# Three weight tiles held in halves at the end of a masked product, and five changes of order

**Trace summary.** One profiled execution on the slowest core, in us unless ns is written; L12 is line 12 of the kernel. 1 busy time (PEld: TensorE's weight loads), 2 busy tenths in 40 slices (PEclk: granted clock), 3 DMA queues, 4 the chain that ended last, 5 costly groups with the idle time before them and its releaser, 6 DMA issues.

```text
span 718.0 us, 11583 instructions
## 1 busy us (share of the span) xinstructions
PE 687.0 (96%) x4714; PEld 498.1 (69%) x4714; DVE 554.3 (77%) x644; ACT 296.8 (41%) x409; POOL 112.7 (16%) x177
## 2 busy tenths in 40 slices
PE   1798899999999999999999999999999999999998
PEld 1343456888688888888888888888885444444544
DVE  5997778999899877677677767776789897595247
ACT  4998977887434432323232323233355132100000
POOL 0000000004003212311321232122010111111200
PEclk9999999999999999999999999999999999999999
DMA  8999998999929999999999999998872989999971
GB/s 363 415 420 421 420 422 343 423 420 316 211 45 192 212 211 203 165 171 194 157 167 174 197 159 162 172 195 145 152 152 46 177 163 183 211 190 230 172 153 59
DMA packets 49963, 161.23 MB, mean 225 GB/s; under 512 B 4216, under 2 KB 4472, under 8 KB 41464
## 3 DMA queue, kind: packets, MB, share of 16 engines
q0 software_dynamic: 38528, 88.09, 67.8%
q1 hardware_dynamic: 11376, 72.41, 24.6%
q10 hardware_dynamic: 8, 0.00, 0.0%
HBM read 246.47 MB, written 2.10 MB: 346 GB/s over the span
## 4 chain that ended last, share of the span: by engine, by line
PE 72%; DVE 12%; DMA 9%; ACT 4%; issue 3%; DVEq 0%; POOL 0%; SPq 0%; ACTq 0%
PE bank L577 39%; PE bank L658 15%; PE bank L520 9%; DMA raw<-in_ctx 5%; PE bank L457 2%; PE bank L523 2%; DMA ring_odd<-in_up 2%; DMA down_scale<-in_down_s 1%; ACT q L762 1%; PE bank L674 1%; PE bank L450 1%; DVE hid_a L1363 1%; DMA X<-in_x 1%; DVE ring L1435 1%; DVE xs L1283 1%
## 5 line engine op out<-in xcount | busy, mean ns | idle before, releaser
L577 PE MATMUL bank<-xc,ring 128*128 128x256 f16 x2016 | 222.7, 273 | 0.2 <-DVE quad L1320 0.2
L577 PEld LDWEIGHTS bank<-xc,ring 128*128 128x128 f16 x2016 | 197.2, 98 | 23.8 <-issue 1.0
L577 PE MATMUL bank<-xc,ring_odd 128*128 128x256 f16 x1024 | 113.9, 273 | 0.8 <-ACT quad L932 0.8
L577 PEld LDWEIGHTS bank<-xc,ring_odd 128*128 128x128 f16 x1024 | 100.1, 98 | 12.6 <-issue 1.1
L457 PE MATMUL bank<-conv,xt 128*128 128x512 f16 x256 | 59.5, 387 | 10.8 <-DVE conv L1089 9.1
L762 ACT ACTIVATE q<-raw,small 128x2048 uint8<-128x2048 f32 x32 | 65.2, 2091 | 3.5 <-DMA raw<-in_ctx 3.3
L457 PEld LDWEIGHTS bank<-conv,xt 128*128 128x128 f16 (+1 forms) x256 | 25.2, 99 | 45.3 <-issue 18.7
L414 POOL DMA_DIRECT2D ring<-in_down x56 | 29.7, 531 | 164.6 <-PE bank L658 137.1
L375 POOL DMA_DIRECT2D ring<-in_gate x28 | 20.3, 725 | 222.4 <-ACT raw L807 111.1
L1089 DVE TENSOR_SCALAR conv<-q,small 128x2048 f16<-128x2048 uint8 x32 | 40.5, 1282 | 10.4 <-ACT q L762 10.0
L658 PE MATMUL bank<-ring,hid_a 128*128 128x512 f16 x208 | 45.8, 379 | 0.7 <-DVE ring L1435 0.5
(11 more groups left out here) (160 smaller groups left out, 962.8 us busy)
## 6 DMA issues: line engine op xcount, KB each, us to landing
raw<-in_ctx SPq DMA_DIRECT2D x32, 1024.0 KB, 17.5
ring<-in_down POOLq DMA_DIRECT2D x56, 512.0 KB, 7.7
raw<-in_mask_t SPq DMA_DIRECT2D x16, 1024.0 KB, 12.5
raw<-in_w_t SPq DMA_DIRECT2D x15, 1024.0 KB, 10.9
ring<-in_gate POOLq DMA_DIRECT2D x28, 512.0 KB, 11.1
ring<-in_up POOLq DMA_DIRECT2D x28, 512.0 KB, 13.4
ring_odd<-in_gate POOLq DMA_DIRECT2D x26, 512.0 KB, 11.0
ring_odd<-in_up POOLq DMA_DIRECT2D x26, 512.0 KB, 13.1
```

Source lines behind the costliest of these rows:

```text
L577: last = nc.tensor.matmul(to[:, g * 2 * P:(g + 1) * 2 * P], w_block(n, x, p)[:, g, k, :], xc[:, c, k, :, :].rearrange("p h r -> p (h r)"), ...
```

**Timings so far.**

- median of 3 runs: 718.46 us (718.35 to 718.95)
- the profiled execution's own time: 719.81 us
- its span: 718.0 us
- TensorE (PE) busy: 687.0 us, 96%
- VectorE (DVE) busy: 554.3 us, 77%
- ScalarE (ACT) busy: 296.8 us, 41%

**Task.**

```python
# x: (2, 128, 2048), ctx: (2, 2048, 2048), all float32
x = x + fake_quant(layernorm(x)) @ fake_quant(ctx)            # stage 1
x = x + layernorm(x) @ (weight * block_mask).T                # stage 2: 2048 x 2048, 32 x 32 blocks on or off
h = layernorm(x)                                              # stage 3: ternary weights with a scale for each row
x = x + (silu(h @ (gate * gate_s).T) * (h @ (up * up_s).T)) @ (down * down_s).T   # FF = 7168
```

**Modification.** Tile 15 is split too, so `SPLIT` ends at 16. A third pair of buffers (`w_hi_third`, `w_lo_third`) holds the halves of tile 14, and tile 15 takes buffer 0 of the old pair. Batch 0's rows of tiles 13, 14 and 15 run first, then batch 1's of the same three, bank by bank. VectorE makes tile 15's low part (`last_low`) behind `t1(0)`. Five changes of order go with it: `add_x(1)` runs behind batch 1's first context tile; batch 0's copies after stage 1 alternate with context tiles 19 to 22; both `product2` of pair 0 run ahead of batch 1's transposes; `silu_half(0, 0, p)` runs in the next pair, between its copies; `down_t2(1)` and `down_t3(1)` run ahead of the group loop.

```diff
--- before.py
+++ after.py
@@ -32,7 +32,7 @@
 CTX_TILES = B * KT
 ATT_TILES = 2 * KT
 LATE = 1
-SPLIT = range(2, KT - 1)
+SPLIT = range(2, KT)
 CHUNKS = FT // 4
 DOWN_TILES = NB * CHUNKS
 HALF = FT // 2
@@ -71,6 +71,10 @@
         with ExitStack() as scope:
             conv = scope.enter_context(nc.sbuf_tensor("conv", [P, CONV, D], F16))
             xt16 = scope.enter_context(nc.sbuf_tensor("xt16", [P, KT * 2 * B * P], F16))
+        with ExitStack() as scope:
+            scope.enter_context(nc.sbuf_tensor("w_third_gap", [P, CONV, D], F16))
+            w_hi_third, w_lo_third = (scope.enter_context(nc.sbuf_tensor(name, [P, D], F32R))
+                                    for name in ("w_hi_third", "w_lo_third"))
         with ExitStack() as scope:
             xc = scope.enter_context(nc.sbuf_tensor("xc", [P, 7, KH, 2, P], F16))
             m5 = scope.enter_context(nc.sbuf_tensor("m5", [P, 2, BANK], F32))
@@ -126,6 +130,13 @@
             down_scale = scope.enter_context(nc.sbuf_tensor("down_scale", [P, D], F32))
         sb("w_region", [P, 2 * 2 * D + 2 * len(SPLIT) * B * P], F32)
         hid = [hid_a, hid_b, hid_c, hid_d]
+
+        def high_of(k):
+
+            return w_hi_third[:, :] if k == KT - 2 else w_hi[:, 0 if k == KT - 1 else k % 2, :]
+
+        def low_of(k):
+            return w_lo_third[:, :] if k == KT - 2 else w_lo[:, 0 if k == KT - 1 else k % 2, :]
 
         def col(n):
             return small[:, n:n + 1]
@@ -469,6 +480,8 @@
                 c = b * KT
                 pe.wait_ge(conv_ready, c + 1)
                 stage1_tile(b, 0, c % CONV, True)
+                if b == 1:
+                    add_x(1)
                 with pe.Fori(0, 2) as i:
                     for m in range(1, 1 + CONV):
                         pe.wait_ge(conv_ready, i * CONV + (c + m + 1))
@@ -501,7 +514,6 @@
 
             def between1():
                 transposes(0, 0, 0)
-                add_x(1)
 
             pe.wait_ge(q_ready, 1)
             transposes(0, 4)
@@ -516,9 +528,9 @@
             def stage2_bank(k, b, j):
                 out, rows, cols = bank[4 * b + j][:, :], slice(b * P, (b + 1) * P), slice(j * BANK, (j + 1) * BANK)
                 if k in SPLIT:
-                    for xs, ws in ((xt_hi, w_hi), (xt_lo, w_hi), (xt_hi, w_lo)):
-                        last = nc.tensor.matmul(out, xs[:, k - SPLIT.start, rows], ws[:, k % 2, cols],
-                                                start=False, stop=False)
+                    for n, (xs, ws) in enumerate(((xt_hi, high_of(k)), (xt_lo, high_of(k)), (xt_hi, low_of(k)))):
+                        last = nc.tensor.matmul(out, xs[:, k - SPLIT.start, rows], ws[:, cols],
+                                                start=False, stop=k == KT - 1 and n == 2)
                     return last
                 return nc.tensor.matmul(out, xt32[:, k, rows], raw[:, (2 * k + 1) % RAW, cols],
                                         start=k == 0, stop=k == KT - 1)
@@ -553,15 +565,15 @@
             pe.wait_ge(fp32_ready, 8)
             stage2_row_tile(0, 1).then_inc(weight_used, 1)
             stage2_row_tile(1, 1).then_inc(weight_used, 1)
-            for k in range(2, KT - 2):
+            for k in range(2, KT - 3):
                 for b in range(B):
                     last = stage2_row_tile(k, b)
                 last.then_inc(weight_used, 1)
 
-            stage2_row_tile(KT - 2, 0)
-            stage2_row_tile(KT - 1, 0)
+            for k in range(KT - 3, KT):
+                stage2_row_tile(k, 0)
             for j in range(NB):
-                for k in (KT - 2, KT - 1):
+                for k in range(KT - 3, KT):
                     last = stage2_bank(k, 1, j)
                     if j == NB - 1:
                         last.then_inc(weight_used, 1)
@@ -626,9 +638,9 @@
                 product1(0, p)
             pe.wait_ge(w_in[0][B21], 32)
             pe.wait_ge(xlo_ready, 4)
-            product2(0, 0)
+            for p in range(2):
+                product2(0, p)
             transposes(1, 4, 3)
-            product2(0, 1)
             pe.wait_ge(w_in[1][B11], 32)
             for p in range(2):
                 pe.wait_ge(x22_copied, p + 1)
@@ -777,8 +789,8 @@
             quantise_affine(1)
             context(*range(6, 14))
             high_halves(4, q1t_at, 1)
-            def x1_copies(b):
-                for j in range(NB):
+            def x1_copies(b, banks=range(NB)):
+                for j in banks:
                     if b == 0:
                         act.wait_ge(x1_read, j + 1)
                     else:
@@ -786,8 +798,10 @@
                     nc.scalar.activation(X[:, b, j * BANK:(j + 1) * BANK], bank[4 * b + j][:, :], ACT.Identity,
                                          bias=0.0, scale=s12).then_inc(x1_copied[b], 1)
 
-            context(*range(14, 23))
-            x1_copies(0)
+            context(*range(14, 19))
+            for j in range(NB):
+                context(19 + j)
+                x1_copies(0, (j,))
             root(2, 0)
             context(23)
             context(*range(24, 28))
@@ -846,9 +860,18 @@
                 for m in range(4):
                     mask_sum(i * 4 + (m + 1), i + (m + 1) // 4, (m + 1) % 4)
                     weights_high(i * 4 + m, m, False)
-            for k in range(KT - 4, KT - 1):
+            for k in range(KT - 4, KT - 2):
                 mask_sum(k + 1, (k + 1) // 4, (k + 1) % 4)
                 weights_high(k, k % 4, False)
+            mask_sum(KT - 1, KT // 4 - 1, 3)
+            for k in range(KT - 2, KT):
+                if k == KT - 1:
+                    act.wait_ge(weight_used, KT - 3)
+                for h in range(2):
+                    half = slice(h * D // 2, (h + 1) * D // 2)
+                    act.wait_ge(weight_ready, k * 2 + (NB - 1 + h))
+                    nc.scalar.activation(high_of(k)[:, half], raw[:, 2 * (k % 4) + 1, half],
+                                         ACT.Copy).then_inc(w_hi_ready, 1)
 
             for j in range(NB):
                 if j == NB - 1:
@@ -923,6 +946,9 @@
                     if n > 0:
                         act.wait_ge(c22_ready, n)
                     nc.scalar.activation(m5[:, p, :], t_bank[p][:, :], ACT.Copy).then_inc(m5_part, 1)
+                if n == 1:
+                    for p in range(2):
+                        silu_half(0, 0, p)
                 if last:
                     hid_high(0, S1)
                 for p in range(2):
@@ -945,8 +971,9 @@
                 nc.scalar.activation(quad_tile(1, 1), q_bank[n % 2][1][:, :], ACT.Copy).then_inc(c21_ready, 1)
                 if last:
                     hid_high(0, S4, (s4_ready, 1))
-                for p in range(2):
-                    silu_half(n, 0, p)
+                if n > 0:
+                    for p in range(2):
+                        silu_half(n, 0, p)
                 if last:
                     hid_high(0, A22)
 
@@ -1241,8 +1268,17 @@
             with dve.Fori(1, KT // 4 - 1) as i:
                 for m in range(4):
                     split_tile(i * 4 + m, i, m)
-            for k in range(KT - 4, KT - 1):
+            def last_low(k):
+                for h in range(2):
+                    half = slice(h * D // 2, (h + 1) * D // 2)
+                    dve.wait_ge(w_hi_ready, 2 * (k - SPLIT.start) + h + 1)
+                    vec.tensor_tensor(low_of(k)[:, half], raw[:, 2 * (k % 4) + 1, half],
+                                      high_of(k)[:, half].bitcast(F32), ALU.subtract).then_inc(w_lo_ready, 1)
+
+            for k in range(KT - 4, KT - 2):
                 split_tile(k, k // 4, k % 4)
+            masked_tile(KT - 2, KT // 4 - 1, 2)
+            last_low(KT - 2)
             masked_tile(KT - 1, KT // 4 - 1, 3, in_halves=True)
 
 
@@ -1365,6 +1401,7 @@
 
             dve.wait_ge(mask_read, 15)
             t1(0)
+            last_low(KT - 1)
             for j in range(NB):
                 dve.wait_ge(sum_done, 7 + j)
                 vec.bn_stats(stats[:, 0, 6 * j:6 * j + 6], bank[j][:, :]).then_inc(x2_read, 1)
@@ -1474,14 +1511,17 @@
             down_t1(1)
             sum1(last - 1)
             sum1(last)
+            down_t2(1)
+            down_t3(1)
 
             for g in range(1, 4):
                 hid_low(g, A11)
                 sum2(g)
                 hid_low(g, A12)
                 hid_low(g, S1)
-                down_t2(2 * g - 1)
-                down_t3(2 * g - 1)
+                if g > 1:
+                    down_t2(2 * g - 1)
+                    down_t3(2 * g - 1)
                 down_t4(2 * g - 1)
                 down_t1(2 * g)
                 hid_low(g, S2)
```

**Outcome.** The kernel needs nearly the same time, 0.42% more.

The changed kernel takes 721.81 us (median of 6 runs, 721.39 to 722.52), the kernel before 718.56 us (718.35 to 718.95) beside it: 1.0042 times as long, with a 95% interval of 1.0031 to 1.0052, so about 3.0 us slower by the ratio (the two medians are 3.25 us apart). The profiled execution took 721.96 us and its span is 720.2 us, 2.2 us more than the span before. The rest of the difference is not in the two traces: the profiled execution of before, 719.81 us, lay 1.25 us above its own median.

A forecast was written before the change was run, and what follows sets the result against it. At the end of stage 2 it saw TensorE without a gap and VectorE nearly full (19.31 of 20 us). Sum: 718.5 + 2.5 (end of stage 2) - 1.3 (small waits) - 2.5 (stage 1) = 717.2 us, range 714.6 to 719.8.

The forecast's parts named there:

- the end of stage 2: End of stage 2: some 4 us wait at tile 15 less 1.5 us saved on TensorE, so about 2.5 us later.
- the gain of stage 1: Stage 1: add_x(1) lies where a wait for converted tiles is likely, batch 0's copies come earlier; about 2.5 us back.
- the small waits: Earlier silu removes the 0.8 us wait for ScalarE's copies, earlier t2 and t3 the down projection's 0.5 us; 1.3 in the sum.
- cheaper products: Tile 15 on TensorE: split products replace float32 ones in both batches; 1.5 us saved.
- some 4 us: Tile 15: TensorE arrives at about 182.9 us, the low halves are there at about 187.4 and 188.6; TensorE waits.
- VectorE has no room for the third buffer to free: End of stage 2: the third buffer frees little, since VectorE has 0.7 us of room in 20 us.
- Moving batch 1's transposes behind a product: Batch 1's transposes: takes a wait away but makes the sums that depend on them later; counted as nothing.
- The forecast's own other side: Slower case, chance 0.23: stage 1 keeps its transfers' pace, its order gives nothing, tile 15's wait remains; about 719.7 us.

**Why the prediction was wrong.**

The forecast was 717.2 us with 719.8 us as its upper end; measured were 721.81. The direction was wrong, though the wait that made the kernel slow had been named. Three terms of the sum were too favourable: the end of stage 2, the gain of stage 1 and the small waits.

**Main cause.** Tile 15 was split, and VectorE makes its low part, in two halves, behind t1, a subtraction of 2.28 us for stage 3, while TensorE has nothing else left that it may run. TensorE stood still for 3.97 us and ran its next seven products at half clock. With tile 15 left whole and everything else of the change kept, the kernel took 716.66 us, 0.9969 of the time before, against 1.0042 for the change: the split as it was made costs 5.2 us. Of that, 4.5 us lie in stage 2 by the traces (104.35 us from its start to stage 3, against 99.87): 4.1 us of delay by the wait, 1.4 us by the half clock and 0.5 us by a wait at tile 4, less about 1.5 us for cheaper products. With batch 1's rows of tile 13 put into the wait, and VectorE's work untouched, the ratio was 0.998; with the low half made ahead of t1, it was 1.0002. Two ways to shorten the wait, and they gave back 4.5 and 2.9 us.

**The wait.** The forecast worked out "some 4 us" from VectorE's order and the durations of t1 and of a subtraction of the same size; 3.97 us is what the trace shows. The mechanism was right, the close agreement is in part luck: its own times, 182.9 for TensorE and 187.4 us for the first low half, make 4.5 us, and in the changed kernel VectorE came to t1 1.4 us sooner than in the kernel before, TensorE to tile 15 only 1.1 us sooner than forecast. That VectorE has no room for the third buffer to free was right too: between 160 and 180 us it was busy 19.76 us of 20, and the third buffer and the new order of the tiles, with tile 15 whole, gave the same ratio (0.9969) as the five orders without them.

**The step that failed first: "Stage 2 thus ends about 2.5 us later against its start".** It was 4 us of wait less 1.5 us for cheaper products. From the point where as many products are left in both, the changed kernel needs 3.68 us more to stage 3. The saving was about right: with tile 15 whole in the same order of tiles, the way from tile 15 to stage 3 took 14.39 us, and in the changed kernel 14.25 us, although 1.4 us of it went to the half clock. What was left out is what a wait of 4 us does to TensorE's clock. The granted clock was 1.00 when the wait began and 0.50 behind it, and seven products lost 1.4 us. The Trainium skill, in "TensorE: Matmul & The Clock Gate", section "Part 1: The HAM clock gate", says that the engine's throttled state (1.2 GHz) is the default and that activity releases it to 2.4 GHz. The trace agrees: 0.50 in the windows behind the wait, 1.00 again from 189 us on.

**The step that failed second: "I expect about 2.5 us back" from stage 1.** The four float32 products of `add_x(1)` did go into the waits for converted tiles: with that call moved alone these fell from 9.1 to 5.9 us, and stage 2 started 3.34 us earlier, and with the whole change 2.86 us (2.0 to 3.3 us in the five profiled kernels that have all five orders). But the forecast carried that lead to the end of the kernel. In stage 2 TensorE can be no further ahead than VectorE and ScalarE mask and split, and VectorE came to tile 1's mask only 1.51 us earlier (103.55 against 105.06 us), behind the mask transfers and batch 1's statistics. The starts of stage 2 on TensorE and of tile 1's mask on VectorE, before:

```profile
98.70 3.60 PE L523 MATMUL bank<-raw,xt 128*128 128x512 f32 x8
105.06 2.36 DVE L1191 TENSOR_TENSOR raw<-raw,blk_on 128x1024 f32<-128x1024 f32 x2
```

and in the changed kernel:

```profile
95.84 3.67 PE L535 MATMUL bank<-raw,xt 128*128 128x512 f32 x8 [0.69 <-DVE raw L1218]
103.55 2.36 DVE L1218 TENSOR_TENSOR raw<-raw,blk_on 128x1024 f32<-128x1024 f32 x2
```

At tile 4 TensorE waited 0.82 us for a low half, 0.5 us of which the split of tile 15 adds: with tile 15 whole that wait was 0.34 us, and 0.32 with the five orders alone. Where the end of stage 2 begins 1.13 us of the lead were left. The lead was an upper bound and the sum took it whole.

**The two small waits.** The 0.8 us before ScalarE's copies and the 0.5 us in the down projection were forecast to go, and both went, 1.3 us in the sum; with the five orders alone the kernel took 716.77 us, 2.2 us (0.31%) less. Moving batch 1's transposes behind a product was counted as nothing: a wait of 0.66 us went, but another of 0.45 us came, and one behind it grew from 0.16 to 0.91 us. In the down projection a wait of 0.80 us for a difference of weights that VectorE makes appeared in a chunk whose order the change does not touch; waits of that sort, of none to 1.4 us in all, differ between the profiles of the other kernels too, so it is not laid to the change. Net, from stage 3 to the end, this profile gains 0.36 us where the sum had 1.3.

**The sum.** The forecast's own other side, 719.7 us if stage 1 gives nothing, was 2 us short, since it held the same 2.5 us for the end of stage 2 and the same 1.3 us for the small waits. By the leads: stage 1 gives 1.13 us where stage 2's end begins, that end takes 3.68, stage 3 and the first down products give 1.24, and the last chunks take 0.88: 2.19 us slower, the difference of the two spans. The other 0.8 us of the 3.0 us that the ratio gives stay open; the profiled execution of before was 1.25 us slower than its median, and why is not known.

**What to carry to other kernels.**

Before work is moved from a long engine to a full one, write down when its last result will be there and what the waiting engine can still run until then: here the split saved TensorE about 1.5 us and made it wait 4. Independent work kept for that moment can be worth more than an earlier result: twelve products moved into the wait took 4.5 us off the changed kernel, the low halves made ahead of t1 took 2.9. Neither made the split pay: the kernel with the tile left whole took 0.9969 of the time before, these two 0.998 and 1.0002. And count a lead won early only up to the next stage whose pace another engine sets.

**What the runs showed of the hardware.**

A wait on TensorE can cost more than its length, and not the same each time. Behind the wait of 3.97 us seven products ran at half clock, the last of them in part, and 1.4 us were lost; behind one of 3.98 us, with the five orders taken back, twelve did, 2.5 us lost. Behind 1.96 us and 1.27 us the clock stayed at 1.00. The kernel before had such a spot as well: in stage 1, behind a wait of 2.71 us that followed a row of shorter ones, its timeline and windows show

```profile
76.29 5.31 PE L457 MATMUL bank<-conv,xt 128*128 128x512 f16 x16 [2.71 <-DVE conv L1089]
```

```profile
77.00:78.00 1.00, 1.00 (x4) 0.40 (x3) 1.00 (x2) 1.00 (x1) 0.00 (x0) 0.50 1.04 434
78.00:79.00 1.00, 1.00 (x4) 0.30 (x2) 1.00 (x2) 1.00 (x2) 0.00 (x0) 0.50 0.98 410
```

Sixteen products took 5.31 us there, 3.6 us at full clock. In the changed kernel the longest wait between 60 and 84 us is 1.51 us, and the clock stays at 1.00 from 60 to 84 us. That is not what stage 1 gained by, though: with `add_x(1)` moved alone a wait of 2.32 us is left, the clock falls to 0.50 again, sixteen products behind it take 5.37 us, and stage 2 starts no later for it.
